# A columns copy of the second convolution's result, read by the attention stage of a graph network

### What is the reference?

```python
# layer 0, its second convolution, and the layer norm behind it
mean = segment_sum(h[src], dst) / max(cnt, 1)
x1 = layernorm(x + mean @ W2_l.T + b2_l + h @ W2_r.T)
# layer 1, attention over the edges (8 heads), then a gated skip
out = segment_sum((v[src] + e) * alpha, dst)
x_r = x1 @ Wskip + bskip
beta = sigmoid(concat([out, x_r, out - x_r]) @ Wbeta)
h = x1 + beta * x_r + (1 - beta) * out
# then statistics of h over all nodes, and a feed-forward network
```

### What was edited?

In the second convolution the normalized rows `xo` are transposed once more on TensorE, four tiles behind, read from PSUM by ScalarE into `xoT`, and stored feature-major as `C.x1T`, beside the rows, which are still stored. In the attention stage SyncE loads `xT` from there, in place of rows and a transpose with its read; PSUM freed so holds a second `pO`. ScalarE issues the message loads of two blocks of each tile, and SyncE those of the other two. The addition that makes `hT` moves from VectorE to GpSimd, one tile behind its other addition.

```diff
 def sage2_phase(nc, C, A):
-    WR, XR, HR, OHR, YR = 4, 4, 4, 3, 3
+    WR, XR, HR, OHR, YR = 4, 4, 4, 3, 4
...
+            def store_features(t):
+                sp.wait_ge(xoT_ready, t + 1)
+                sp.dma_start(C.x1T[:, t * TILE:(t + 1) * TILE], xoT[:, t % 3, :]).then_inc(xoT_out[t % 3], 16)
...
+            def back(t):
+                pe.wait_ge(out_ready, t + 1)
+                if t:
+                    pe.wait_ge(xoT_ready, t)
+                for b in range(NB):
+                    mm = T.transpose(pX[:, b * P:(b + 1) * P], xo[:, t % YR, b, :], C.ident[:, :])
+                mm.then_inc(back_ps, 1)
...
+            for t in range(NT + 5):
...
+                if t >= 5:
+                    back(t - 5)
...
+            def read_back(t):
+                act.wait_ge(back_ps, t + 1)
+                if t >= 3:
+                    act.wait_ge(xoT_out[t % 3], 16 * (t // 3))
+                S.activation(xoT[:, t % 3, :], pX[:, :], ACT.Copy).then_inc(xoT_ready, 1)
...
 def attn_phase(nc, C):
-    WR, XR, HR, OHR, TR = 4, 3, 4, 4, 3
+    WR, XR, HR, OHR, TR = 4, 5, 4, 4, 3
...
+        def load_messages(eng, t, first, last):
+            k = t % WR
+            starts = nc.values_load_multi_w_load_instructions(
+                C.ptr[0:1, NB * t + first:NB * t + last], engines=(eng.engine,), min_val=0, max_val=EROWS + P * (OV - 1))[1]
+            for b in range(first, last):
+                eng.dma_start(win[:, k, b, :], C.msga[ds(starts[b - first], P), :]).then_inc(win_in[k], 16)
...
             def nodes(t):
-                sp.dma_start(xin[:, k, :, :], rows_tile(C.x1, t)).then_inc(x_in[k], 16)
+                sp.dma_start(xT[:, k, :], C.x1T[:, t * TILE:(t + 1) * TILE]).then_inc(x_in[k], 16)
...
+            def mix(t):                      # on GpSimd
+                q, k = t % TR, t % HR
+                pool.wait_ge(gain_ready, t + 1)
+                pool.wait_ge(sum_ready, t + 1)
+                nc.gpsimd.tensor_tensor(hT[:, k, :], gain[:, q, :], sumT[:, q, :], ALU.add).then_inc(h_ready, 1)
...
             def turn(t):                     # on TensorE
-                for b in range(NB):
-                    mm = T.transpose(pX[:, b * P:(b + 1) * P], xin[:, t % XR, b, :], C.ident[:, :])
-                mm.then_inc(x_ps, 1)
...
             def read(t):                     # on ScalarE
-                S.activation(xT[:, q, :], pX[:, :], ACT.Copy).then_inc(xT_ready, 1)
...
             for t in range(NT):
                 if t + 1 < NT:
                     read(t + 1)
+                if t + WR < NT:
+                    act.wait_ge(agg_done, t + 1)
+                    load_messages(act, t + WR, NB // 2, NB)
...
-            def mix(t):                      # on VectorE
+            def gate(t):
                 V.tensor_tensor(gain[:, q, :], dif[:, q, :], beta[:, q, :], ALU.mult).then_inc(gain_ready, 1)
-                V.tensor_tensor(hT[:, k, :], gain[:, q, :], sumT[:, q, :], ALU.add).then_inc(h_ready, 1)
```

More of the change, by code:

```diff
@@ L775, in sage2_phase @@
         pR = [ps("prow_" + "abc"[q], [P, NB, D]) for q in range(3)]
-        pover = ps("pover", [P, D])
+        pX = ps("pxo", [P, TILE])
         gathered = C.gathered["sage2"]
@@ L785, in sage2_phase @@
         rstd_made, shift_ready, out_ready = sem("rstd_made"), sem("shift_ready"), sem("out_ready")
-        over = Overflow(nc, C, "sage2", sb, sem, pover[:, :], D, C.big[0:B3, :], B2, 0, 2)
+        over = Overflow(nc, C, "sage2", sb, sem, pX[:, 0:D], D, C.big[0:B3, :], B2, 0, 2)
+        xoT = sb("xoT", [P, 3, TILE])
+        back_ps, xoT_ready = sem("back_ps"), sem("xoT_ready")
+        xoT_out = [sem(f"xoT_out{k}") for k in range(3)]
         block = ctx.enter_context(nc.Block())
@@ L806, in _ @@
             over.sync(sp)
-            for t in range(2, NT + 6):
+            for t in range(2, NT + 8):
                 if t < NT:
                     nodes(t)
-                if t >= 6:
+                if 6 <= t < NT + 6:
                     store(t - 6)
+                if t >= 8:
+                    store_features(t - 8)
+            for k in range(3):
+                sp.wait_ge(xoT_out[k], 16 * ((NT - 1 - k) // 3 + 1))
             for k in range(YR):
@@ L850, in turn @@
                 mm.then_inc(row_ps, 1)
+            def back(t):
+                pe.wait_ge(out_ready, t + 1)
+                if t:
+                    pe.wait_ge(xoT_ready, t)
+                else:
+                    pe.wait_ge(over.done, 1)
+                for b in range(NB):
+                    mm = T.transpose(pX[:, b * P:(b + 1) * P], xo[:, t % YR, b, :], C.ident[:, :])
+                mm.then_inc(back_ps, 1)
             sums(0)
-            for t in range(NT + 1):
+            for t in range(NT + 5):
                 if t + 1 < NT:
@@ L857, in _ @@
                     product(t)
-                if t >= 1:
+                if 1 <= t <= NT:
                     turn(t - 1)
+                if t >= 5:
+                    back(t - 5)
         @block.scalar
@@ L883, in apply @@
                     act.wait_ge(out_in[k], 16 * (t // YR))
+                    act.wait_ge(back_ps, t - YR + 1)
                 for b in range(NB):
@@ L887, in apply @@
                 ins.then_inc(out_ready, 1)
+            def read_back(t):
[3 more added lines that the diff above has]
+                S.activation(xoT[:, t % 3, :], pX[:, :], ACT.Copy).then_inc(xoT_ready, 1)
             read(0)
-            for t in range(NT + 3):
+            for t in range(NT + 6):
+                if t >= 6:
+                    read_back(t - 6)
                 if t + 1 < NT:
                     read(t + 1)
-                if t >= 3:
+                if 3 <= t < NT + 3:
                     apply(t - 3)
@@ L1349, in attn_phase @@
         win = sb("win", [P, WR, NB, AW])
-        xin = sb("xin", [P, XR, NB, D])
         oh = sb("oh", [P, OHR, NB, P])
@@ L1355, in attn_phase @@
         outT = sb("outT", [P, TR, TILE])
-        xT = sb("xT", [P, TR, TILE])
+        xT = sb("xT", [P, XR, TILE])
         sumT = sb("sumT", [P, TR, TILE])
@@ L1362, in attn_phase @@
         pagg = [ps("pagg_" + "ab"[q], [P, NB, 2 * P]) for q in range(2)]
-        pO, pX, pS, pG = ps("pout", [P, TILE]), ps("px", [P, TILE]), ps("pskip", [P, TILE]), ps("pgate", [P, TILE])
+        pO = [ps("pout_" + "ab"[q], [P, TILE]) for q in range(2)]
+        pS, pG = ps("pskip", [P, TILE]), ps("pgate", [P, TILE])
         win_in = [sem(f"win_in{k}") for k in range(WR)]
@@ L1369, in attn_phase @@
         den_made, rden_made, outr_ready, deg_made = sem("den_made"), sem("rden_made"), sem("outr_ready"), sem("deg_made")
-        out_ps, x_ps, skip_ps, gate_ps = sem("out_ps"), sem("x_ps"), sem("skip_ps"), sem("gate_ps")
-        outT_ready, xT_ready, sum_ready = sem("outT_ready"), sem("xT_ready"), sem("sum_ready")
+        out_ps, skip_ps, gate_ps = sem("out_ps"), sem("skip_ps"), sem("gate_ps")
+        outT_ready, sum_ready = sem("outT_ready"), sem("sum_ready")
         beta_ready, dif_ready, gain_ready, h_ready = sem("beta_ready"), sem("dif_ready"), sem("gain_ready"), sem("h_ready")
@@ L1381, in windows @@
             def windows(t):
-                k = t % WR
                 if t >= WR:
                     sp.wait_ge(agg_done, t - WR + 1)
-                starts = nc.values_load_multi_w_load_instructions(
-                    C.ptr[0:1, NB * t:NB * (t + 1)], engines=(sp.engine,), min_val=0, max_val=EROWS + P * (OV - 1))[1]
-                for b in range(NB):
-                    sp.dma_start(win[:, k, b, :], C.msga[ds(starts[b], P), :]).then_inc(win_in[k], 16)
+                load_messages(sp, t, 0, NB // 2)
             def nodes(t):
@@ L1392, in nodes @@
                 if t >= XR:
-                    sp.wait_ge(x_ps, t - XR + 1)
-                sp.dma_start(xin[:, k, :, :], rows_tile(C.x1, t)).then_inc(x_in[k], 16)
+                    sp.wait_ge(gate_ps, t - XR + 1)
+                    sp.wait_ge(sum_ready, t - XR + 1)
+                sp.dma_start(xT[:, k, :], C.x1T[:, t * TILE:(t + 1) * TILE]).then_inc(x_in[k], 16)
             def store(t):
@@ L1410, in _ @@
         def _(pool):
+            def mix(t):
+                q, k = t % TR, t % HR
+                pool.wait_ge(gain_ready, t + 1)
+                pool.wait_ge(sum_ready, t + 1)
+                if t >= HR:
+                    pool.wait_ge(h_out[k], 16 * (t // HR))
+                    pool.wait_ge(stats_made, t - HR + 1)
+                nc.gpsimd.tensor_tensor(hT[:, k, :], gain[:, q, :], sumT[:, q, :], ALU.add).then_inc(h_ready, 1)
             for t in range(NT):
                 q = t % TR
+                if t >= 1:
+                    mix(t - 1)
                 pool.wait_ge(outT_ready, t + 1)
[L1414 to L1417, removed]
+                pool.wait_ge(x_in[t % XR], 16 * (t // XR + 1))
+                if t >= TR:
+                    pool.wait_ge(h_ready, t - TR + 1)
```

(34 more changed lines are left out.)

### What does the profiler show before the change?

The page is one execution under the profiler, slowest core; times in us unless marked ns, Lnnn a source line. Parts: engine busy times, 40 slices in busy tenths (PEclk is TensorE's granted clock), DMA queues, the critical chain, the costliest instruction groups (busy, mean ns, idle before and its releaser), DMA issues. The chain is left out here.

```text
span 5222.0 us, 69477 instructions
## 1 busy us (share of the span) xinstructions
PE 4151.1 (79%) x18116; PEld 2796.4 (54%) x18116; DVE 2979.5 (57%) x10134; ACT 2067.6 (40%) x5016; POOL 2975.4 (57%) x3075
## 2 busy tenths in 40 slices
PE   2566767767998499989999799998898856666777
PEld 2344444444555366644444377776788833435665
DVE  4333357761222799955555433332677779985676
ACT  0122234441111233345555455554222257773444
POOL 0677677767775133322222365553777667766776
PEclk9788889896777799999999899999999977766666
DMA  9677767762221566644444355554899967765555
GB/s 320 161 210 209 219 180 212 209 188 56 55 55 44 188 171 172 176 125 145 143 144 145 117 159 163 163 163 136 271 308 310 290 181 209 210 189 136 157 159 146
DMA packets 1146046, 913.22 MB, mean 175 GB/s; under 512 B 147201, under 2 KB 1005212, under 8 KB 1145657
## 3 DMA queue, kind: packets, MB, share of 16 engines
q1 hardware_dynamic: 1012745, 663.81, 42.9%
q0 software_dynamic: 94288, 206.16, 14.6%
q10 hardware_dynamic: 38624, 38.82, 2.4%
HBM read 572.26 MB, written 361.84 MB: 179 GB/s over the span
## 5 line engine op out<-in xcount | busy, mean ns | idle before, releaser
L1229 POOL DMA_INDIRECT ga_win<-scratch_big,c_idx x392 | 372.3, 950 | 246.5 <-issue 96.4
L1229 POOL DMA_INDIRECT gb_win<-scratch_big,c_idx x392 | 382.1, 975 | 128.3 <-issue 119.6
L621 POOL DMA_INDIRECT sa_win<-scratch_big,c_idx x392 | 372.4, 950 | 127.1 <-issue 115.9
L1229 POOL DMA_INDIRECT gc_win<-scratch_big,c_idx x392 | 372.2, 950 | 125.9 <-issue 117.1
L1229 POOL DMA_INDIRECT sb_win<-scratch_big,c_idx x392 | 371.9, 949 | 125.9 <-issue 117.0
L1229 POOL DMA_INDIRECT po_win<-scratch_big,c_idx x392 | 371.7, 948 | 125.2 <-issue 113.3
L2592 POOL TENSOR_TENSOR ff_small<-ff_small,ff_half_pow 128x4 f32<-128x4 f32 x98 | 98.8, 1008 | 540.1 <-DVE ff_small L2560 540.1
L1417 POOL TENSOR_TENSOR at_sumT<-at_outT,at_xT 128x512 f32<-128x512 f32 x98 | 151.8, 1549 | 408.5 <-DVE at_hT L1549 304.9
L1675 PE MATMUL ga_prow<-c_wg,ga_h1T 128*128 128x256 f32 x1568 | 354.6, 379 | 1.8 <-ACT ga_outb L1716 1.8
L1675 PEld LDWEIGHTS ga_prow<-c_wg,ga_h1T 128*128 128x128 f32 x1568 | 297.8, 190 | 84.3 <-issue 48.8
L1716 ACT ACTIVATE ga_outb<-ga_prow,c_dinv 128x256 f32<-128x256 f32 x392 | 153.8, 475 | 271.7 <-PE ga_prow L1675 271.7
(11 more groups left out here) (563 smaller groups left out, 11197.6 us busy)
## 6 DMA issues: line engine op xcount, KB each, us to landing
scratch_big<-ga_outb SPq DMA_DIRECT2D x98, 512.0 KB, 3.5
gb_rin<-scratch_big SPq DMA_DIRECT2D x98, 512.0 KB, 5.7
at_win<-scratch_msga SPq DMA_DIRECT2D x392, 68.5 KB, 1.9
scratch_big<-in_x ACTq DMA_DIRECT2D x1, 25088.0 KB, 91.5
sa_xT<-in_xT SPq DMA_DIRECT2D x98, 256.0 KB, 3.3
scratch_sT<-sa_hT SPq DMA_DIRECT2D x98, 256.0 KB, 3.6
scratch_big<-sa_hrow SPq DMA_DIRECT2D x98, 256.0 KB
sb_hT<-scratch_sT SPq DMA_DIRECT2D x98, 256.0 KB, 3.9
```

What stands on the lines that cost most here:

```text
L621: pool.indirect_dma_start(out=win[:, k, b, :], out_offset=None, in_=C.big[0:B2, :], in_offset=bass.IndirectOffsetOnAxis(ap=C.idx[:, 0, at: ...
L1229: pool.indirect_dma_start(out=win[:, k, b, :], out_offset=None, in_=table, in_offset=bass.IndirectOffsetOnAxis(ap=idx[:, at:at + 1], axis= ...
```

### What were the times without the change?

| | before |
|---|---|
| time, median of 3 | 5220.11 us (5214.17 to 5224.04) |
| the profiled execution, time / span | 5223.83 / 5222.0 us |
| busy over the span: PE / DVE / ACT / POOL | 79% / 57% / 40% / 57% |
| second convolution: first and last store of x1 issued | 696.5 and 1174.2 us |
| attention: first and last h made (L1549) | 1779.2 and 2229.4 us |
| HBM read / written | 572.26 / 361.84 MB |

### What did the forecast say?

The tensor engine was to bound the attention stage, GpSimd's gathers the second convolution. From 5220 us, 46 us came off in attention and 3 us were added for the second convolution: 5177 us, range 5152 to 5203.

### Did it help?

Faster: a run takes 1.2% less time than it did.

With the change the kernel takes 5162.02 us (median of 4 runs, 5151.55 to 5162.71), against 5221.73 us before on the same chip: a ratio of 0.988, 95% interval 0.9867 to 0.9892, or some 60 us. The profiled execution took 5161.66 us with a span of 5159.6 us.

The account below looks back on a forecast made before the run.

Parts of the forecast that it names:

- The gain in the attention stage: Attention stage: some 0.5 us less a tile, 98 x 0.5 = 49 us, less 3 us for waits, 46 us.
- TensorE is the limit after the change: Attention stage: without x transposes the tensor engine falls to about 4.05 us a tile, above the vector engine's 3.67.
- 0.12 us a tile for idle time: Attention stage: a tile was expected at 4.17 us, above the tensor engine's 4.05 us of work.
- 3 us for waits between GpSimd and VectorE: Attention stage: 3 us taken off the 49 us gain for waits between these two engines.
- 4.69 us a tile: Attention stage before the change: 64 tiles in a window of 300 us, the step the saving starts from.
- Sync gives half its message loads to ScalarE; I take that as fitting: Attention stage: ScalarE, busy 112.77 of 300 us and losing one read, can take these loads; no gain was counted.
- the price of its like, 1.56 us: Attention stage: GpSimd's addition for h costs 1.56 us like its other one; two take 3.1 us, under the period.
- The second convolution was to lose 3 us, at most 13: Second convolution: GpSimd's gathers set 5.08 us a tile; added transposes, read and store cost 3 us, bounded by 13.
- The strongest way to the other side: Store makes second convolution DMA-bound, 51 us more; ScalarE holds attention at 4.6 us a tile; 5262 us; slower: chance 0.05.

### Why was the prediction right, and its sum too small?

The prediction was 5177 us, in a range of 5152 to 5203; the kernel takes 5162.02 us, against 5221.73 before. The direction and the range held, in part by luck, as the third point below says. The gain in the attention stage was put at 46 us, and 68.6 were measured from its first to its last h.

The main cause of the gain: the attention stage ran in three lanes that were almost equally full, and the change unloads all three. SyncE's DMA issues were the fullest, at 4.46 us for a regular tile and more with its slower ones, and the stage went at its pace, 4.64 us a tile on average; the tensor engine had 4.39 and VectorE 4.36 us of work. After the change the tensor engine alone is full, at 3.95 us, and the stage went from 450.2 to 381.6 us. (The steps below are averages over the stage, whose last three tiles take about 3 us each; in its middle they are 4.71 us before, 4.39 where they say 4.34 or 4.35, and 3.96 after.) That it takes all three is shown by runs:

- With the sharing of the message loads alone the kernel took 5189.13 us, and a tile 4.35 us: SyncE was relieved, and the tensor engine and VectorE, full together, then set the pace.
- With the whole change but the sharing it took 5218.64 us: SyncE alone holds the stage at 4.56 us a tile, with 1.8 us of waits in 300.
- With all but the reading of the feature-major copy (the columns) in the attention stage it took 5193.84 us, with the tensor engine full at 4.35 us a tile.
- With all but the move of h to GpSimd it took 5226.42 us, 4.67 us a tile. That run also let GpSimd's other addition start early, beside a VectorE product that then took 1013 ns for 681; with that addition held back as in the kernel before it took 5193.01 us, with VectorE full at 4.34 us a tile.

So the sharing gives 31 us by itself, the other two parts without it 3 us, and the columns and the move of h give the next 30 only together and on top of it; each of these two, added to the sharing without the other, leaves the step at 4.35 and 4.34 us, where the sharing alone has it.

Point by point:

- "TensorE is the limit after the change" was right, as was the mechanism of its saving, 0.44 us a tile. Its level was wrong. The prediction put it at 4.49 - 0.44 = 4.05 us, from busy time over a window, where matmul ends are modelled. From one skip product to the next is 3.95 us. That is 0.10 us on 98 tiles, 10 us.
- The prediction then added 0.12 us a tile for idle time, and 3 us for waits between GpSimd and VectorE. Neither was there: in 300 us the tensor engine was busy 299.71. The idle time of before was not a property of the pattern but the mark of SyncE's lane, and it went with it. This is another 15 us. To these 25 us come 2 from rounding 0.52 us a tile down to 0.5, and 5 go off, as the saving was counted from 4.69 us a tile where the stage averaged 4.64. That makes 22 us; 22.6 were missed in the stage.
- "Sync gives half its message loads to ScalarE; I take that as fitting" treated as a side matter what the runs show to be the first half of the gain, and the condition of the other half. The question put was whether ScalarE could bear it, and not what it takes off SyncE; the busy shares of the page leave DMA issuing out. A prediction of the same change without this part, made by the same steps, would have given the same 43 us for the kernel, and been wrong by 40: without the sharing it took 5218.64 us, 3 us less than the kernel before. That the forecast held owes something to luck here: the part that it gave no price was in the change.
- h on GpSimd was taken at the price of its like, 1.56 us. It costs 1.65, as it starts while VectorE's one-hot, with both inputs in SBUF, is under way (1.26 us where it met none), and the other addition fell from 1.56 to 1.27 us, as it now meets operations of VectorE that read PSUM. Together 2.92 us for 3.95 us of period: off the path, as forecast.
- The second convolution was to lose 3 us, at most 13, as GpSimd's gathers set its pace at 5.08 us a tile. With the store alone it lost 2.4 us (2.4 to 4.9 in all traces with the store), and the kernel, at 5222.90 us, none that can be told from the scatter. DMA's share rose from 0.72 to 0.86 and moved next to nothing. The strongest way to the other side, 5262 us, asked for a DMA-bound second convolution and a held-up ScalarE; neither came.

What stays open: why single DMA issues on SyncE take up to 1.65 us where the median is 0.34. And stages without an edit differ by up to 9 us between executions, in the edge stage 579 to 588 us, so that the kernel's time can't be accounted for to the last few us.

### What carries over to other kernels?

Where a stage has several lanes that are full within some per cent, count each by itself, in time from one start to the next, and the queue that issues DMAs among them: it has no busy share on the page, and here it was the fullest. A change to one of them is worth the distance to the next, 0.29 us a tile here, and the next two had to be cut together. An operation moved to another engine, or freed to start earlier, is priced with what it will run beside: one wait less cost 33 us here.

### What did the runs show of the hardware?

Where an operation of VectorE with two inputs in SBUF met one of GpSimd, the one that started second paid. The product took 681 ns by itself and 1013 ns on average when GpSimd's addition had started before it; the addition took 1.27 us without such company, and 1.57 us when VectorE's one-hot, also with two inputs in SBUF, had started first. The price was the overlap less some 0.13 us: the product lost 0.33 us for an overlap of 0.47, the addition 0.30 for 0.43, and h on GpSimd, behind the one-hot, 0.39 for 0.52 (means over 74 to 88 tiles). `at_outr`, with one input in PSUM, took 0.69 us beside the addition as without it.

The Trainium skill says the same in "SBUF — State Buffer", section "Who interferes with whom": a VectorE instruction with two SBUF inputs contends with a GpSimd instruction that reads SBUF, and issue order decides who blocks. The traces agree: 1013 for 681 ns in one order, 1.57 for 1.27 us in the other.

Issuing is not small where a tile is 4 us. Four loads with addresses read at run time, one plain load and one store took SyncE 4.46 us a tile, of which about 1.5 us went by before the first load, where the addresses are read (one load of 0.30 us, four register operations of 0.15 us and the gaps between); two queues in place of one gave 31 us.

The Trainium skill, in "DMA: Bandwidth & Descriptors", section "Issuing engines are not separate DMA queues", says that issuing from several engines only saves the time to initiate on the sequencer, "which is usually small relative to the DMA itself". The mechanism agrees; here that saving was 31 us of 5220.
